# Edge passes of a four-layer graph network: both turnings of the rows through one bank with counts of their own, two residuals by transposes, and a new order of work

### What is the reference?

```python
x = _layernorm(x + L0(x, edge_attr, edges))   # attention q[dst]*k[src]*e0, softmax by target, MLP
x = _layernorm(x + L1(x, edges))              # GAT, 4 heads, layernorm, gelu
x = _layernorm(x + L2(x, edges))              # GATv2 with 8 heads, GATv2 with 1 head, linear
x = _layernorm(x + L3(x, edge_attr, edges))   # GAT with edge features, 4 heads
# the heart of every layer, for the edges sorted by target:
e_max = jax.ops.segment_max(e, dst, num_segments=N)
e_exp = jnp.exp(e - e_max[dst])
denom = jax.ops.segment_sum(e_exp, dst, num_segments=N)
out = jax.ops.segment_sum(h[src] * (e_exp / denom[dst])[..., None], dst, num_segments=N)
```

### What was edited?

Three things are changed, in the edge passes only.

1. The steps srcT, dstT and dst get semaphores of their own (ahead), so srcT need not wait for all steps of the turn before. Both turnings go through one bank F (A in pass 2a, B in the others), dstT after ScalarE has copied the source rows out. srcT waits for the last reader of that bank in the turn before; waits that it carried for the other bank move to the step that first writes it.
2. In passes 1 and 3 the residual (xd) is added by transposes against the identity instead of products with the centering matrix.
3. All start times of the edge passes are new, with one list for the even streams and one for the odd ones; streams 2 and 3 follow two periods after 0 and 1, and every period is 10. One more turn stands ahead of each loop.

```diff
     def done(self, u, i, name):
+        if name in self.ahead:
+            return self.ahead_sems[u], i * len(self.ahead) + self.ahead.index(name) + 1
         return self.sems[u], i * len(self.names) + self.names.index(name) + 1 + self.primed
...
-        "1": (17.969, (0.917, 0.917, 3.256, 17.156, 7.626, 10.634, 20.484, 9.032, 15.069, 20.484, 27.548, 30.637, 33.159,
...
+        "1": (10.000, (0.866, 3.880, 11.481, 15.577, 5.546, 16.544, 18.800, 11.126, 15.174, 19.483, 20.032, 20.589, 22.093, 22.093,
...
+    groups = len(lists)
...
+        for (engine, step), start in zip(chain, lists[u % groups], strict=True):
+            now = start + u // groups * groups * period
...
-def every_turn(engine, run, peeled, first=1):
+def every_turn(engine, run, peeled, first=2):
...
+AHEAD = ("srcT", "dstT", "dst")
...
+        F = A if layer == "2a" else B
...
                 elif step == "dstT":
                     act.wait_ge(*g.PE.done(u, i, "dstT"))
-                    act_copy(act, g, u, xd[u][:, :], B(u))
+                    if not (isinstance(i, int) and i == 0):
+
+                        act.wait_ge(*g.PE.done(u, i - 1, "y0"))
+                    act_copy(act, g, u, xd[u][:, :], F(u), done=g.act_ahead)
...
+            def centered_and_rows(u, tile, centered):
+
+                for t in range(TILES):
+                    pe.matmul(A(u)[:, tile_cols(t)], tile[:, tile_cols(t)], c.center[:, :], start=True, stop=False)
+                    ins = pe.matmul(A(u)[:, tile_cols(t)], centered[:, tile_cols(t)], c.ident[:, :], is_transpose=True,
+                                    start=False, stop=True)
+                ins.then_inc(g.pe_out[u], 1)
...
                 if step == "srcT":
 
+                    if first_turn:
+                        pe.wait_ge(*g.DVE.before(u, i))
+                    elif layer == "2a":
+                        pe.wait_ge(*g.DVE.done(u, i - 1, "sv"))
+                    elif layer in ("0", "1"):
+                        pe.wait_ge(*g.ACT.done(u, i - 1, "relu0" if layer == "0" else "gelu1"))
+                    else:
+                        pe.wait_ge(*g.DVE.done(u, i - 1, "h4" if layer == "2b" else "agg"))
+                    pe.wait_ge(src_ready[u], (i + 1) * (16 if layer == "0" else 16 * TILES))
+                    pe_transposes(pe, g, u, F, src_rows[u], g.pe_ahead)
+                elif step == "dstT":
+
+                    pe.wait_ge(*g.ACT.done(u, i, "srcT"))
+                    pe.wait_ge(dst_ready[u], (i + 1) * (16 * TILES if layer == "0" else 16))
+                    pe_transposes(pe, g, u, F, dst_rows[u], g.pe_ahead)
+                elif step == "k":
                     pe.wait_ge(*g.DVE.before(u, i))
-                    if layer == "2a":
-                        pe.wait_ge(stored[u], i * stores + 16)
-                    if layer in ("1", "2b") and not (isinstance(i, int) and i == 0):
-
-                        pe.wait_ge(*g.ACT.done(u, i - 1, "x2" if layer == "1" else "x3"))
-                    pe.wait_ge(src_ready[u], (i + 1) * (16 if layer == "0" else 16 * TILES))
-                    pe_transposes(pe, g, u, A, src_rows[u])
-                elif step == "dstT":
-                    pe.wait_ge(dst_ready[u], (i + 1) * (16 * TILES if layer == "0" else 16))
-                    pe_transposes(pe, g, u, B, dst_rows[u])
...
                 elif layer == "1" and step == "l":
+                    if not first_turn:
+
+                        pe.wait_ge(*g.ACT.done(u, i - 1, "x2"))
...
                 elif step == "y1":
                     pe.wait_ge(*g.ACT.done(u, i, "gelu1"))
-                    pe_rows(pe, g, u, A, [(act_T[u], c.center[:, :]), (xd[u], c.center[:, :])])
+                    centered_and_rows(u, act_T[u], xd[u])
...
                 elif step == "y3":
                     pe.wait_ge(*g.DVE.done(u, i, "agg"))
-                    pe_rows(pe, g, u, A, [(agg[u], c.center[:, :]), (xd[u], c.center[:, :])])
+                    centered_and_rows(u, agg[u], xd[u])
...
-                    ins = v.tensor_tensor_scan(xd[u][:, :], keep[u][:, :], B(u)[:, ::-1], before, ALU.mult, ALU.add)
+                    if layer != "2b" and not (isinstance(i, int) and i == 0):
+
+                        v.wait_ge(*g.PE.done(u, i - 1, {"1": "y1", "2a": "o", "3": "y3"}[layer]))
+                    v.tensor_tensor_scan(xd[u][:, :], keep[u][:, :], F(u)[:, ::-1], before, ALU.mult, ALU.add)\
+                     .then_inc(g.dve_ahead[u], 1)
```

More of the change, by code:

```diff
@@ L77, with __init__ @@
 class Steps:
-    def __init__(self, sems, primed=0):
+    def __init__(self, sems, primed=0, ahead_sems=None):
         self.sems, self.primed, self.names = sems, primed, []
+        self.ahead_sems, self.ahead = ahead_sems, []
     def done(self, u, i, name):
+        if name in self.ahead:
+            return self.ahead_sems[u], i * len(self.ahead) + self.ahead.index(name) + 1
         return self.sems[u], i * len(self.names) + self.names.index(name) + 1 + self.primed
@@ L99 @@
         279.636, 271.296, 279.636, 281.615, 296.435, 299.774, 311.372, 308.362, 310.448, 319.538,
[22 rows of a table removed]
[26 rows of a table added]
 }
 def order_of_work(chain, phase, streams):
-    period, starts, delays = PLAN[phase]
+    period, *lists = PLAN[phase]
+    groups = len(lists)
     placed = []
     for u in range(streams):
[L136 to L142, removed]
+        for (engine, step), start in zip(chain, lists[u % groups], strict=True):
+            now = start + u // groups * groups * period
             placed.append((now % (streams * period), u, int(now // (streams * period)), engine, step))
@@ L180, in plan @@
     for steps, engine in ((g.PE, "PE"), (g.ACT, "ACT"), (g.DVE, "DVE"), (g.POOL, "POOL")):
-        steps.names = [step for of, step in chain if of == engine and not step.startswith(UNCOUNTED)]
+        steps.names = [step for of, step in chain if of == engine and not step.startswith(UNCOUNTED) and step not in AHEAD]
+        steps.ahead = [step for of, step in chain if of == engine and step in AHEAD]
+AHEAD = ("srcT", "dstT", "dst")
 UNCOUNTED = ("store", "gather", "put", "dst_gather", "scatter")
@@ L215, in pe_rows, with pe_transposes, act_copy @@
     ins.then_inc(g.pe_out[u], 1)
-def pe_transposes(pe, g, u, bank, rows):
+def pe_transposes(pe, g, u, bank, rows, done=None):
     for t in range(TILES):
         ins = pe.transpose(bank(u)[:, tile_cols(t)], rows[:, t, :], g.c.ident[:, :])
-    ins.then_inc(g.pe_out[u], 1)
-def act_copy(act, g, u, out, source, func=ACT.Copy, bias=0.0, scale=1.0):
-    act.activation(out, source, func, bias=bias, scale=scale).then_inc(g.act_out[u], 1)
+    ins.then_inc((done or g.pe_out)[u], 1)
+def act_copy(act, g, u, out, source, func=ACT.Copy, bias=0.0, scale=1.0, done=None):
+    act.activation(out, source, func, bias=bias, scale=scale).then_inc((done or g.act_out)[u], 1)
 def act_squares(act, g, u, rows, sums):
@@ L269, in phase_tiles @@
     g.pe_out, g.act_out, g.dve_out, g.pool_out = (g.sems(n) for n in ("pe_out", "act_out", "dve_out", "pool_out"))
-    g.PE, g.ACT, g.POOL = Steps(g.pe_out), Steps(g.act_out), Steps(g.pool_out)
-    g.DVE = Steps(g.dve_out, primed)
+    g.pe_ahead, g.act_ahead, g.dve_ahead = (g.sems(n) for n in ("pe_ahead", "act_ahead", "dve_ahead"))
+    g.PE, g.ACT, g.POOL = Steps(g.pe_out, 0, g.pe_ahead), Steps(g.act_out, 0, g.act_ahead), Steps(g.pool_out)
+    g.DVE = Steps(g.dve_out, primed, g.dve_ahead)
     g.A = lambda u: g.c.psum[:, 2 * u, :]
@@ L1216, in work @@
                     if layer == "2b":
-                        act_copy(act, g, u, xs[u][:, :], A(u), ACT.Identity, c.value_bias2[:, 0:1])
+                        act_copy(act, g, u, xs[u][:, :], F(u), ACT.Identity, c.value_bias2[:, 0:1], done=g.act_ahead)
                     else:
-                        act_copy(act, g, u, xs[u][:, :], A(u))
+                        act_copy(act, g, u, xs[u][:, :], F(u), done=g.act_ahead)
                 elif step == "dstT":
                     act.wait_ge(*g.PE.done(u, i, "dstT"))
-                    act_copy(act, g, u, xd[u][:, :], B(u))
+                    if not (isinstance(i, int) and i == 0):
+                        act.wait_ge(*g.PE.done(u, i - 1, "y0"))
+                    act_copy(act, g, u, xd[u][:, :], F(u), done=g.act_ahead)
                 elif step == "k":
@@ L1324, in work @@
                 src, dst, first, second = xs[u][:, :], xd[u][:, :], t1[u][:, :], t2[u][:, :]
+                first_turn = isinstance(i, int) and i == 0
                 if step == "srcT":
-                    pe.wait_ge(*g.DVE.before(u, i))
-                    if layer == "2a":
-                        pe.wait_ge(stored[u], i * stores + 16)
-                    if layer in ("1", "2b") and not (isinstance(i, int) and i == 0):
-                        pe.wait_ge(*g.ACT.done(u, i - 1, "x2" if layer == "1" else "x3"))
@@ L1333, in work @@
-                    pe.wait_ge(src_ready[u], (i + 1) * (16 if layer == "0" else 16 * TILES))
```

(13 more changed lines are left out.)

### What did one profiled run look like?

How to read it: one execution, slowest core, us unless ns; L and a number is a source line. 1 busy time by engine, 2 the same in 40 slices (tenths; PEclk the granted TensorE clock), 3 DMA queues, 4 the chain that set the end, 5 groups by cost and what they waited for, 6 DMA issues and landing times. The chain is left out here.

```text
span 4128.7 us, 73525 instructions
## 1 busy us (share of the span) xinstructions
PE 3562.1 (86%) x20329; PEld 2545.7 (62%) x20561; DVE 3585.6 (87%) x6756; ACT 2983.1 (72%) x9806; POOL 2298.1 (56%) x2305
## 2 busy tenths in 40 slices
PE   3999999999968999987999969999957777677776
PEld 2888888888855666654666645555534444355554
DVE  3899999999977898877999959999969999688886
ACT  2999999999957888876999965555546666344443
POOL 1577777777767767723333324333155563477776
PEclk9999999999989999998999989999989999899998
DMA  1455555555544443414444424555345554444442
GB/s 48 131 150 150 149 150 154 153 154 152 150 131 102 103 102 95 101 46 120 115 116 117 118 78 130 138 137 139 94 122 148 144 145 124 115 130 118 120 121 65
DMA packets 719106, 503.27 MB, mean 122 GB/s; under 512 B 141745, under 2 KB 621335, under 8 KB 718960
## 3 DMA queue, kind: packets, MB, share of 16 engines
q1 hardware_dynamic: 533072, 362.39, 32.4%
q0 software_dynamic: 56528, 81.64, 7.8%
q10 hardware_dynamic: 129360, 57.82, 5.1%
HBM read 304.28 MB, written 200.10 MB: 122 GB/s over the span
## 5 line engine op out<-in xcount | busy, mean ns | idle before, releaser
L1162 POOL DMA_INDIRECT slot_src_rows<-x,src_table_cols x392 | 410.7, 1048 | 530.2 <-PE psum L221 288.9
L640 ACT ACT_TABLE_LOAD x397 | 509.4, 1283 | 7.0
L232 ACT ACTIVATE node_z<-psum 128x128 f32<-128x128 f32 x1568 | 419.0, 325 | 24.0 <-PE psum L212 15.5
L1162 POOL DMA_INDIRECT slot2a_src_rows<-x,src_table_cols x196 | 187.9, 959 | 359.8 <-PE psum L221 238.6
L1162 POOL DMA_INDIRECT slot2b_src_rows<-xl,src_table_cols x196 | 277.7, 1417 | 182.5 <-PE psum L221 136.0
L232 ACT ACTIVATION_READ_ACCUMULATOR node_z<-psum 128x1 f32 x1568 | 348.2, 227 | 0.0
L232 ACT ACTIVATE slot_logit<-psum 128x128 f32<-128x128 f32 x980 | 256.3, 281 | 68.9 <-PE psum L212 64.9
L1166 POOL DMA_INDIRECT slot_dst_rows<-in_x,dst_gather_cols x196 | 214.9, 1097 | 97.3 <-issue 50.3
L1187 POOL DMA_INDIRECT out_nodes<-slot_new,out_index x196 | 215.4, 1099 | 94.1 <-issue 58.5
L995 POOL DMA_INDIRECT node_gathered<-in_x,src_cols x196 | 236.7, 1208 | 47.1 <-issue 47.1
L212 PE MATMUL psum<-center,slot_t 128*128 128x128 f32 x1176 | 223.0, 294 | 27.5 <-ACT slot_t L226 18.8
(11 more groups left out here) (413 smaller groups left out, 12181.9 us busy)
## 6 DMA issues: line engine op xcount, KB each, us to landing
x<-node_x SPq DMA_DIRECT2D x294, 256.0 KB, 2.7
slot_neg<-neg SPq DMA_DIRECT2D x147, 256.0 KB, 4.9
node_xT<-in_x_T SPq DMA_DIRECT2D x98, 256.0 KB, 3.1
out_nodes<-node_x SPq DMA_DIRECT2D x98, 256.0 KB, 2.7
x<-slot_new ACTq DMA_DIRECT2D x98, 256.0 KB, 5.3
slot_keep<-keep SPq DMA_DIRECT2D x98, 256.0 KB, 4.3
slot_dst_rows<-x SPq DMA_DIRECT2D x98, 256.0 KB, 5.5
xl<-node_xl SPq DMA_DIRECT2D x98, 128.0 KB, 2.9
```

Of the source, the lines that this page charges most:

```text
L232: ins = act.activation(g.z[u][:, t, :], rows[:, t, :], ACT.Square, scale=float(D ** -0.5), accum_out=sums[u][:, t:t + 1])
L640: act.add_instruction(mybir.InstLoadActFuncSet(name=nc.get_next_instruction_name(), ins=[], outs=[], act_func_set_id=wanted[0]))
L1162: pool.indirect_dma_start(src_rows[u][:, t, 0:src_width], None, table, column(c.src_table_cols[order], u, i, t))\
```

### How fast was the old version?

| what | value |
|---|---|
| time, median of 3 | 4132.89 us |
| span of the profiled execution | 4128.7 us |
| PE / DVE / ACT / POOL busy | 3562.1 / 3585.6 / 2983.1 / 2298.1 us (86 / 87 / 72 / 56%) |
| table loads on ACT | 397, 509.4 us |
| edge passes, from one barrier to the next (read from stretches of 25 us) | about 1230 to 1850, 1850 to 2450, 2450 to 3000, 3000 to 3525, 3525 to 4129 us |

### What was predicted before the run?

Each edge pass was taken as bounded by a nearly full engine, not the same one in each. Gains of 5 (pass 0), 5 (pass 3), 18 (pass 1) and 10 us (filling, draining) made 38: 4133 to 4095 us, range 4055 to 4132.

### Did it help?

The kernel now needs 1.7% less time.

After the change the kernel takes 4066.43 us, the median of 4 runs (4061.93 to 4067.75), against 4133.76 us in the runs beside it: ratio 0.9834, 95% interval 0.9820 to 0.9848. That is 67 us faster; 38 us had been forecast, with a range of 4055 to 4132 us.

What follows compares the result with a forecast made beforehand.

Steps and rivals of the forecast that it cites:

- Passes 2a and 2b stay where they are: Steady stretches of passes 2a and 2b: VectorE busy 25.00 and 24.94 of 25 us, nothing taken from it, so no gain.
- Pass 3 is filled by GpSimd, and 5 us are to be had: Pass 3: GpSimd's 19.5 of 25 us busy plus issue time fill the stretch, none of it removed; 5 us gain taken.
- Pass 0 has only 2% open, taken as 5 us: Pass 0: TensorE at 24.5 of 25 us keeps all its work; about 2% of 585 us open, 5 us taken.
- Pass 1 gains 18 us, at most 31: Pass 1, 11.25 us a chunk: VectorE's 23.6 of 25 us is the floor, 31 us over 49 chunks; 18 us taken.
- 1.0 us off TensorE a chunk and shared table loads help pass 1: Pass 1: residual by transposes saves TensorE 1.0 us a chunk, bank free sooner; pairs of streams may share table loads.
- Filling and draining fall by 10 us: Ends of the five passes: a shorter chain cuts filling and draining by about 2 us each, 10 us.
- The risk: Passes 2a and 2b: a shared-bank wait of 3.1 us reaches VectorE each turn, costing 80 us, about 4175 us; slower 0.14.

### Why was the prediction right in direction and range, and short on size?

The kernel became 67 us faster (4133.76 to 4066.43 us). The forecast of 38 us had its range right, but its terms missed both ways: passes 0 and 1 gave 60 us where 23 were taken, and filling and draining rose where 10 us less were taken.

The main cause is the new order of work in passes 0 and 1, with the ScalarE table loads that its pairs of streams share and the waits that let it run: pass 0 lost 22.3 us (626.2 to 603.9) and pass 1 lost 37.9 us (600.1 to 562.2). None of the parts does this alone. With the old start times put back the changed kernel took 4409.44 us, the residual by transposes alone left the kernel before at 4136.83 us, and with as many table loads as before in the new order the two passes took 628.7 and 633.8 us.

- **Passes 2a and 2b stay where they are: right.** They had been read as full on VectorE (25.00 and 24.94 of 25 us). They moved by -2.2 and +0.1 us. Pass 2a was as full on TensorE, though, which had been passed over (448.32 of 450 us): four transposes more a chunk, in the kernel before, made it 18.0 us longer.
- **Pass 3 is filled by GpSimd, and 5 us are to be had: right in cause, and the size was luck.** GpSimd's busy time and its issue time together had been seen to fill the stretch, and the pass gained 7.0 us. With one of four scatters left out it fell by 49.6 us, as it would where GpSimd sets the pace. But the 7.0 us are what two larger things leave, and neither had been seen. At both ends of the pass GpSimd had waited 35.6 us for VectorE's last step, and it waits there no more. Against that its 392 transfers, which take 1.0 us or about 1.7 as they fall against VectorE's work, took 461.64 us in place of 435.88. So the pace of a full GpSimd can be changed by moving or adding VectorE's work: an added operation of 0.68 us a chunk, in the changed kernel, made the pass 21.4 us shorter.
- **Pass 0 has only 2% open, taken as 5 us: wrong, it gained 22.3.** The step that failed is the reading of TensorE's 24.5 of 25 us as a floor. With four transposes a chunk added to the kernel before, TensorE took 5% more instructions in the same stretch at nearly the same busy share (98.0 and 98.5%), and the pass grew by only 5.7 us; the changed kernel does the old work at a pace of 11.40 us in place of 11.96. The busy time of a chunk's work isn't fixed: 441.06/450 x 11.96 = 11.72 us before and 447.89/450 x 11.40 = 11.35 us after. One VectorE operation more (0.68 us a chunk) in the kernel before made the pass 28.5 us longer, of 33 possible, though VectorE was idle a tenth of the time. So a cycle of steps through several engines, VectorE among them, is the likely limit; it fits these numbers and wasn't followed in the trace.
- **Pass 1 gains 18 us, at most 31: right in cause, mis-sized, it gained 37.9.** It was the largest term, and the pass went to VectorE's limit (24.97 of 25 us) as named. The size was taken as about half of the ceiling without a reason, and the order reached all of it. The ceiling was a little low too. VectorE's busy time for a chunk was 422.55/450 x 11.28 = 10.59 us and became 399.43/400 x 10.43 = 10.41 us. Its instructions, summed one by one, take 11.8 us a chunk in both kernels, so they overlap more and aren't shorter.
- **1.0 us off TensorE a chunk and shared table loads help pass 1: right in kind, but the first was mis-sized and they don't add up one by one.** The residual by transposes had been priced by the turning of the target rows, at 28.9 us for 40 chunks; it took 51.7 us in pass 3, and the relief was 0.45 us a chunk there and 0.46 in pass 1. It is worth 14.4 us of pass 1 in the new order and 0 alone in the old one. Half the table loads alone took 12.7 us off pass 1 in the old order and nothing off pass 0; in the new order, giving the loads back costs 71.6 us in pass 1 and 24.8 in pass 0. Both savings in the old order together left pass 1 at 588.4 us, 26 us above the changed kernel.
- **Filling and draining fall by 10 us: wrong, they rose by 15.4 us** (257.9 to 273.3 us over the five passes). The chain at the start of a pass isn't shorter: both turnings now follow each other through one bank with a copy between. That this is what made it longer wasn't tested. In pass 3 the drain is 4.1 us longer.
- **The risk was real, and the order is what kept it away.** It had been said that the wait in the shared bank may reach VectorE and cost 80 us in 2a and 2b. With the new waits and the old order the kernel takes 4409.44 us, and pass 2a alone loses 152 us, 2.8 us at every chunk's target scan. So the split counts and the shared bank together give nothing in the old order. By the code, what they do is to let an order start a chunk before the last steps of the one before it.

What stays open: how much of the gain in passes 0 and 1 an order made anew for the old waits would reach, since none was at hand; what the split counts and the one bank are worth apart; and why 2b, with no edit in it, takes between 526.5 and 537 us in runs that differ elsewhere.

### What carries over to other kernels?

A busy share of 98% in one stretch need not be a floor: add an instruction and see whether it costs its whole time, and count instructions per stretch beside the busy share. Read the ends of a pass as well as its middle, for an engine that is full in the middle may wait at both ends, as GpSimd did for 35.6 us. Where engines hand work to each other in a fixed order, the pace can be set by their waits with no engine full, and then a saving may count only once the order is made for it; the lighter residual measured at nothing in the old order and at 14 us in the new one. A change of waits and one of order should be priced together: apart, this one's waits cost 276 us.

### What did the runs show of the hardware that had not been expected?

GpSimd's indirect transfers of 128 rows take 1.0 us, or 1.3 to 2 us when they begin while a VectorE instruction of 512 columns with both inputs in SBUF is running: 93 of 96 that began with over 0.5 us of it to go were long in the changed kernel, each ended 0.75 to 0.83 us after it, and none of the other 296 was long. An instruction that VectorE begins after the transfer didn't lengthen it there. In the kernel before with four transposes more a chunk, 8 of 392 were long in place of 65, and pass 3 was 33 us shorter for it.

Four transposes of 128x128 more a chunk, recorded as 0.6 us of TensorE's busy time (24.0 us for 160), cost 17.7/49 = 0.36 us a chunk in pass 0 of the changed kernel, where TensorE was busy 447.89 of 450 us, and 18.0/49 = 0.37 us in pass 2a of the kernel before, where it was busy 448.32 of 450 us. In pass 0 of the kernel before, at 441.06 of 450 us, they cost 5.7/49 = 0.12 us.
